# Two-layer graph network on one core: the first layer's one-hots made by ScalarE and VectorE alone

## What was changed

The list of chunks whose last one-hot GpSimd makes goes away, with its semaphore, its waits and the operation. In the first layer ScalarE makes two instead of one of chunk 5's three one-hots, VectorE one as before; of chunk 6's three ScalarE makes one as before and VectorE two instead of one. GpSimd keeps the splitting of the edge features, and all of its work in the second layer.

```diff
-    ACT_TILES = [[1, 2, 1, 2, 1, 1, 1], [2, 2, 2, 3, 2, 2, 2]]
+    ACT_TILES = [[1, 2, 1, 2, 1, 2, 1], [2, 2, 2, 3, 2, 2, 2]]
...
-    POOL_ONE_HOTS = [5, 6]
...
-            def one_hot(z, n, i, k):
-                a, t = CHUNKS[k] - 1, START[k] + CHUNKS[k] - 1
-                pool.wait_ge(z.hi_ready, block_done(n))
-                pool.wait_ge(z.scattered, ring_free(n * NK + k))
-                pool.sem_inc(s_pool_waits, 1)
-                nc.gpsimd.tensor_scalar(hoh[:, k, a, :], iota_hi[:], hi8[:, i, t:t + 1], None, ALU.is_equal
-                                        ).then_inc(z.hoh_pool, 1)
...
                     if not z.l:
                         split_edges(z, b, n, u, i)
-                        for k in POOL_ONE_HOTS:
-                            one_hot(z, n, i, k)
...
-                dve.wait_ge(z.hoh_pool, n * len(POOL_ONE_HOTS) + len(POOL_ONE_HOTS))
...
-                for a in range(KEPT[z.l] + ACT_TILES[z.l][k], CHUNKS[k] - (not z.l and k in POOL_ONE_HOTS)):
+                for a in range(KEPT[z.l] + ACT_TILES[z.l][k], CHUNKS[k]):
...
-                elif k in POOL_ONE_HOTS:
-                    pe.wait_ge(z.hoh_pool, one_hot_done(n, k))
```

More of the change, by code:

```diff
@@ L234, in __init__ @@
                 self.g_copied = sem(f"g_copied{l}")
-                self.hoh_pool = sem(f"hoh_pool{l}")
                 self.abs_ready = sem(f"abs_ready{l}")
@@ L279, in among_free @@
             return n * len(some) + (some.index(k) + 1)
-        def one_hot_done(n, k):
-            return n * len(POOL_ONE_HOTS) + (POOL_ONE_HOTS.index(k) + 1 + U * len(POOL_ONE_HOTS))
         def passes(eng):
@@ L474, in _ @@
                 pool.sem_inc(z.rows_ready, 2)
-                pool.sem_inc(z.hoh_pool, U * len(POOL_ONE_HOTS))
                 pool.sem_inc(z.half_ready, CR)
```

## What the kernel has to compute

```python
# x (3125, 16); src, dst (103125,), sorted by dst; edge_attr_16 (103125, 16)
# first layer
messages = jnp.einsum('eu,ev,uvw->ew', x[src], x[dst], W_tp)
out = zeros.at[src].add(messages)
x = layernorm(x + out @ weight.T + bias)
# second layer
bond_mats = (edge_attr_16 @ kernel + bias).reshape(E, 16, 16)
msgs = jnp.einsum('eij,ej->ei', bond_mats, x[dst])
x = layernorm(x + segment_sum(msgs, src))
```

## Where the time went without the edit

| | |
|---|---|
| median of 3 runs | 1106.98 us |
| profiled execution, its span | 1106.21 us, 1104.5 us |
| VectorE (DVE) busy over the span | 1044.3 us, 95% |
| TensorE (PE), ScalarE (ACT), GpSimd (POOL) busy | 835.9 us, 809.1 us, 815.7 us |
| GpSimd's one-hots (L548) | 66 of 1574 ns, 103.5 us |
| their start in two blocks in a row | 225.66 us, 237.24 us |
| ScalarE's distances (L683), both layers | 792 of 612 ns, 452.8 us |

### Profiler output for the unedited kernel

One profiled execution on the slowest core, in us unless ns is written; L12 is line 12 of the kernel. 1 busy time (PEld: TensorE's weight loads), 2 busy tenths in 40 slices (PEclk: granted clock), 3 DMA queues, 4 the chain that ended last, 5 costly groups with the idle time before them and its releaser, 6 DMA issues.

```text
span 1104.5 us, 28861 instructions
## 1 busy us (share of the span) xinstructions
PE 835.9 (76%) x6672; PEld 490.0 (44%) x6672; DVE 1044.3 (95%) x1735; ACT 809.1 (73%) x1559; POOL 815.7 (74%) x982
## 2 busy tenths in 40 slices
PE   2588878888888787248788787878787878787875
PEld 2344444444444443124454454545454545454542
DVE  6799999999999997769999999999999999999996
ACT  1588777877877870157878887888788787878784
POOL 2465655646556560089999999999999999999995
PEclk9999999999999999578988898889888888988897
DMA  1576666666666654234435353535353535444440
GB/s 51 169 215 202 187 193 196 195 197 192 191 201 187 195 149 125 72 91 127 128 110 140 106 146 96 153 97 156 95 154 99 149 101 142 111 129 124 127 127 24
DMA packets 122418, 156.02 MB, mean 141 GB/s; under 512 B 25393, under 2 KB 109865, under 8 KB 122352
## 3 DMA queue, kind: packets, MB, share of 16 engines
q1 hardware_dynamic: 122385, 155.66, 49.9%
HBM read 114.52 MB, written 41.09 MB: 141 GB/s over the span
## 4 chain that ended last, share of the span: by engine, by line
DVE 24%; issue 16%; PE 12%; POOL 8%; DVEq 1%; POOLq 1%; ACT 1%; DMA 0%; SPq 0%; ACTq 0%
PE ps L1045 8%; DVE work L878 8%; DVE vst L866 8%; POOL work L557 4%; DVE msg L888 4%; POOL eighth L580 2%; PE ps L1032 2%; PE ps L1021 1%; DVE hoh L859 1%; DVE yq L973 1%; POOL work L570 1%; DVE work L969 1%; POOL msg L588 1%; ACT mpart L705 1%; POOL mpart L598 0%
## 5 line engine op out<-in xcount | busy, mean ns | idle before, releaser
L1045 PE MATMUL ps<-hoh,vst 125*128 125x392 f16 x3300 | 658.0, 349 | 206.5 <-DVE vst L866 195.8
L1045 PEld LDWEIGHTS ps<-hoh,vst 125*128 125x128 f16 x3300 | 309.3, 102 | 488.5 <-DVE vst L866 221.8
L683 ACT ACTIVATE habs<-iota_hi,nodes 125x392 f32<-125x392 f16 x792 | 452.8, 612 | 3.6 <-DVE nodes L843 1.9
L694 ACT ACTIVATE hoh<-habs 125x784 f16<-125x784 f32 (+2 forms) x462 | 346.2, 750 | 23.6 <-DMA one_hots_kept<-hoh 23.6
L557 POOL TENSOR_TENSOR work<-work 125x512 f32<-125x512 f32 (+1 forms) x231 | 315.0, 1364 | 56.8 <-issue 52.0
L878 DVE TENSOR_TENSOR work<-ps,gparts 125x1024 f32<-125x1024 f32 (+1 forms) x231 | 253.5, 1099 | 19.4 <-PE ps L1032 18.4
L859 DVE TENSOR_SCALAR hoh<-iota_hi,nodes 125x392 f16<-125x392 f16 x561 | 242.5, 465 | 0.1
L866 DVE TENSOR_TENSOR vst<-mpart,nodes 125x1024 f16<-125x1024 f16 (+1 forms) x231 | 222.8, 965 | 1.1 <-POOL mpart L598 1.1
L548 POOL TENSOR_SCALAR hoh<-iota_hi,nodes 125x392 f16<-125x392 f16 x66 | 103.5, 1574 | 135.7 <-PE ps L1045 135.7
L866 DVE TENSOR_TENSOR vst<-gparts,nodes 125x1024 f16<-125x1024 f16 (+1 forms) x231 | 156.1, 676 | 0.0
L570 POOL TENSOR_TENSOR work<-work 125x256 f32<-125x256 f32 (+1 forms) x231 | 154.8, 670 | 0.3 <-issue 0.3
(11 more groups left out here) (108 smaller groups left out, 351.9 us busy)
## 6 DMA issues: line engine op xcount, KB each, us to landing
dstb<-dst_scratch SPq DMA_DIRECT2D x68, 781.2 KB, 4.9
one_hots_kept<-hoh SPq DMA_DIRECT2D x231, 98.0 KB, 4.5
hoh<-one_hots_kept SPq DMA_DIRECT2D x231, 98.0 KB, 2.0
est<-edge_parts SPq DMA_DIRECT2D x70, 293.0 KB, 4.7
edge_parts<-eparts SPq DMA_DIRECT2D x33, 293.0 KB
nodes<-nodes_kept SPq DMA_DIRECT2D x35, 212.5 KB, 2.6
nodes_kept<-nodes SPq DMA_DIRECT2D x33, 212.5 KB, 3.6
efr<-in_edge_dram SPq DMA_DIRECT2D x33, 195.3 KB
```

The source lines that it names most:

```text
L683: ins = nc.scalar.activation(habs[:, c, a, :], iota_hi[:], ACT.Abs, bias=hi8[:, i, t:t + 1], scale=-1.0)
L694: nc.scalar.activation(hoh[:, k, KEPT[z.l]:KEPT[z.l] + m, :], habs[:, c, 0:m, :], ACT.Relu, bias=1.0, scale=-1.0).then_inc(z.hoh_act, 1)
L1045: ins = nc.tensor.matmul(acc, vst[:, k, a, g, :], hoh[:, k, a, :], start=False, stop=False, skip_group_check=True)
```

## On the chip

Change in run time: -1.8%.

The kernel takes 1086.66 us (median of 4 runs, 1086.46 to 1088.19) against 1106.57 us before in the same session: 19.9 us less, ratio 0.9823, 95% interval 0.9806 to 0.9840. I had forecast 1098.5 us with a range down to 1090; the gain is more than twice what was forecast.

A forecast was written before the change was run, and what follows sets the result against it. VectorE was taken to bound the first layer: 0.54 us a block saved less 0.28 for one more one-hot, 0.26 net, times 33 blocks is 8.6 us; forecast 1098.5 us, range 1090 to 1105.

The forecast's parts named there:

- VectorE sets the pace of the first layer: First layer: VectorE is busy 335.5 of 340 us, 11.43 of each 11.58 us block, and sets the end.
- GpSimd's one-hots slow VectorE's, 0.54 us a block: First layer: GpSimd's two one-hots (3.13 us) slow VectorE's one-hots beside them; removing them saves VectorE 0.54 us a block.
- One more one-hot costs VectorE 0.28 us a block: First layer, chunk 6: VectorE makes one more one-hot, at 0.26 to 0.31 us a block, 0.28 in the sum.
- The splitting moves earlier and "may cost or give some tenths of a microsecond a block": GpSimd splits edge features (about 3.5 us a block) once landed, disturbing other VectorE work; some tenths of a us either way.
- the whole net gain of 0.26 us: First layer, VectorE: 0.54 saved less 0.28 added is 0.26 us a block, times 33 blocks 8.6 us.
- ScalarE takes 0.93 us a block out of its waits: First layer: ScalarE's added distance and chunk 5 thresholding, 0.93 us a block, must come out of its 2.6 us idle time.
- The rival that these waits would stay: ScalarE's 2.6 us of waits don't shrink: block 12.5 us, kernel about 1137 us; slower by over 0.2% had chance 0.09.

## Looking back

### Why the forecast gain was less than half of the measured one

The main cause of the outcome is that GpSimd disturbs VectorE less, and half or somewhat more of the gain comes from where GpSimd's splitting of the edge features falls among VectorE's instructions. What VectorE's instructions lose beside GpSimd's fell from 2.43 to 1.60 us a block. The change took GpSimd's two one-hots away, and with them the wait for TensorE that had held the splitting back. The splitting then began behind VectorE's spread of chunk 3, or beside that of chunk 4, instead of during that of chunk 2. Holding it back again in the changed kernel, until the spread of chunk 2 was done, cost 12.5 us (1086.7 to 1099.2 us); moving it alone in the kernel before, behind the spread of chunk 3, won 12.9 us (1106.0 to 1093.1 us).

Neither run changed the place alone and exactly, so the rows are a third measure. In a block of the kernel before, the instructions beside GpSimd's one-hots took 0.52 us more than the same ones elsewhere (two one-hots 0.80 us and not 0.54, three 1.04 and not 0.78). Those beside the splitting took 1.91 us more (two one-hots 0.69 and not 0.54, high parts 0.92 and not 0.17, a large spread 1.00 and not 0.68, two one-hots 1.23 and not 0.54). The rest of a block is VectorE's own work, to which the change adds one one-hot, 0.24 us; in the other two kernels, what a block takes above that work is put down to the splitting. That makes the table an estimate:

| us a block | length | own work | lost beside one-hots | lost beside the splitting |
|---|---|---|---|---|
| kernel before | 11.59 | 9.16 | 0.52 | 1.91 |
| changed kernel, splitting held back | 11.42 | 9.40 | none | 2.02 |
| changed kernel | 11.00 | 9.40 | none | 1.60 |

The length is the mean from one maximum over the edge features to the next, without the first and the last blocks. By this count the new place is worth 0.31 us a block, about 10 us, and the held place is about 0.1 us a block dearer than the old one. The three measures give about 10, 12.5 and 12.9 of the 19.9 us.

The rest is the exchange of the one-hots, 0.52 - 0.24 = 0.28 us a block or 9 us by the rows. By the runs it was worth 6.8 us with the splitting near its old place (1106.0 to 1099.2 us) and 6.4 us with it near its new one (1093.1 to 1086.7 us).

- **VectorE sets the pace of the first layer: right.** It was busy 335.5 of 340 us before and 335.1 after. The first layer became 19.9 us shorter, and the second stayed at 675 us.
- **GpSimd's one-hots slow VectorE's, 0.54 us a block: right in kind, and near in size.** The rows give 0.52. With the added work in both kernels, taking the one-hots away and holding the splitting near its old place was worth 14.2 us (1113.4 to 1099.2 us), 0.43 us a block; the held place, about 0.1 us dearer by the table, would make up the difference.
- **One more one-hot costs VectorE 0.28 us a block: nearly right.** With the added work alone and GpSimd's pair kept running into a spare tile, the kernel took 1113.4 us against 1106.0, 0.22 us a block (0.26 by the end of the first layer, 426.0 against 417.3 us).
- **The splitting moves earlier and "may cost or give some tenths of a microsecond a block": the step that failed.** I saw the move and gave it no number: in the sum it stood at zero. It measured about 10 to 12.9 us over 33 blocks, 0.31 to 0.39 us a block, larger than the whole net gain of 0.26 us that I had summed; it accounts for nearly all of the 11.4 us that lie between the forecast gain of 8.5 us and the measured 19.9. The three measured differences, +7.4 - 14.2 - 12.5 = -19.3 us, are no check of it: they lie along one path from the kernel before to the one after, so they must add up to the total but for the drift of the kernel before between two sessions. The check from another side is the splitting moved alone, -12.9 us.
- **ScalarE takes 0.93 us a block out of its waits: right in kind, a little large.** Its busy time grew from 9.0 to about 9.8 us a block (264.4 and 302.1 of 340 us). Its wait for the gather fell from 1.7 to 0.2 us a block. The rival that these waits would stay, and the time rise to about 1137 us, did not come true. With both waits together near 1 us a block ScalarE has little left to give.

Could the term have been read beforehand? What was at stake could. In the kernel before, GpSimd's first subtraction costs VectorE about 0.75 us in every block. Mostly the instruction that makes the high parts loses it (0.92 us); where that one slips in just as the subtraction starts (0.17 us), the masks behind it lose it instead (1.32 us and not 0.56). A large spread takes 0.68 or 1.00 us, and two one-hots 1.23 us beside the last subtraction (0.54 us where GpSimd is silent):

```profile
299.13 0.97 POOL L535 TENSOR_TENSOR er<-efr,eparts 125x400 f32<-125x400 f32 x1 [0.18 <-POOL eparts L532]
299.22 0.93 DVE L843 TENSOR_TENSOR nodes<-srcr,lor 125x25 f32<-125x25 int16 x1
...
300.06 0.56 DVE L845 TENSOR_TENSOR nodes<-lor,iota_lo 125x800 f16<-125x800 int16 x1
...
300.55 1.00 DVE L866 TENSOR_TENSOR vst<-gparts,nodes 125x1024 f16<-125x1024 f16 x1
...
301.18 1.17 POOL L541 TENSOR_TENSOR eparts<-er,eparts 125x400 bf16<-125x400 f32 x1 [0.18 <-POOL eparts L538]
...
301.47 1.23 DVE L859 TENSOR_SCALAR hoh<-iota_hi,nodes 125x392 f16<-125x392 f16 x2
...
310.80 0.99 POOL L535 TENSOR_TENSOR er<-efr,eparts 125x400 f32<-125x400 f32 x1 [0.26 <-POOL eparts L532]
310.82 0.17 DVE L843 TENSOR_TENSOR nodes<-srcr,lor 125x25 f32<-125x25 int16 x1
...
310.91 1.32 DVE L845 TENSOR_TENSOR nodes<-lor,iota_lo 125x800 f16<-125x800 int16 x1
```

That is 0.75, 0.32 and 0.69 us, near 1.8 us a block at stake in where the splitting falls. How much of that the new place would save could not be read there, as the place itself now follows the landing of the features. In the new one the splitting lies beside the maximum over the edge features, which took 555 ns in the mean in both kernels, overlapped or not, and beside the long window one-hot, which lost 0.25 us (1.05 to 1.30 us). It is not free either: it also falls beside small spreads, whose mean rose from 555 to 767 ns.

The page "SBUF — State Buffer" of the Trainium skill, section "Who interferes with whom", says that GpSimd and VectorE share one pair of ports. For some of VectorE's instructions, those with two inputs in SBUF among them, one of the two engines waits for the whole instruction of the other, and on this chip a reduction on VectorE never takes part. Two rows agree: 0.17 us became 0.92 beside a GpSimd instruction of 0.97 us, and the maximum stayed at 555 ns. One does not: the large spread has two inputs in SBUF, and yet in the kernel before it took its usual 0.68 us when it began inside GpSimd's pair of one-hots (225.66 to 228.79 us). There the measurement decides:

```profile
226.78 0.68 DVE L866 TENSOR_TENSOR vst<-gparts,nodes 125x1024 f16<-125x1024 f16 x1
```

What stays open: which of the two engines gives way in each collision, and with it the exact cost of a place, was not isolated. No run took GpSimd's one-hots away with the splitting exactly in its old place. The held-back splitting did not land exactly there, and by the table about 4 us pass between the 12.5 and the 14.2 us on that account. The 12.5 us is also a difference of whole kernels; in the two profiled executions the first layer ended 14.3 us apart (397.4 and 411.7 us).

### What to carry to other kernels

When a change takes work off one engine, ask what the rest of that engine's work was waiting behind: it will slide, and on an engine that disturbs the bottleneck its new place is a term of the sum. Price it by the bottleneck's own instructions, each alone and beside the other engine, and put the disturbing work beside those that its rows show slowed little or not at all, here the maximum over the edge features. One wait that only shifts such work can be worth as much as moving work between engines, here 12.9 us of 1106.0.

### What the runs showed of the hardware that I had not expected

- A very short VectorE instruction can lose most of a GpSimd instruction's length: 0.17 us of work took 0.92 us beside GpSimd's 0.97 us subtraction. The loss does not go by the instruction's own length: beside one of GpSimd's subtractions the high parts (0.17 to 0.92 us), the masks (0.56 to 1.32), a small spread (0.55 to 1.30) and a large one (0.68 to 1.43) each lost 0.75 or 0.76 us.
- In this kernel GpSimd's comparisons are gentle and its two-input arithmetic is not. A pair of one-hots, 3.13 us long, cost VectorE 0.52 us a block by the rows and 0.43 us by the difference of two kernels, while the large spreads beside it stayed at 0.68 us; four splitting instructions of 3.5 us in all stretched the high parts, a spread and two one-hots by about 1.8 us. Why the two differ is not shown.
- GpSimd loses too: the splitting's first subtraction took 982 ns in the mean before and 1333 ns in the new place, while VectorE gained. There this costs nothing that the time shows, since GpSimd waited 177.9 us out of 300 for the features to land.
